# A new order for the last steps of a softmax loop, two copies given to VectorE, and wider head sums in a linear attention

### What does this kernel compute?

```python
h = _layernorm(x, ln1_g, ln1_b)
q, k, v = (h @ Wq), (h @ Wk), (h @ Wv)            # 16 heads of 8
scores = jnp.einsum('bqhd,bkhd->bhqk', q, k) / jnp.sqrt(jnp.float32(Dh))
ctx = jnp.einsum('bhqk,bkhd->bqhd', softmax(scores), v)
x = x + ctx @ Wo
...
def rms_norm_multihead(x, weight):                # linear attention: per head of 8
    return x * jax.lax.rsqrt(jnp.mean(x * x, axis=-1, keepdims=True) + EPS) * weight
Q = rms_norm_multihead((X @ Wq.T).reshape(B, L, H, d), q_norm_w)
V = rms_norm_multihead((X @ Wv.T).reshape(B, L, H, d), v_norm_w)
W = jnp.cumsum(jnp.einsum('blhd,blhe->blhde', K, V), axis=1)
out = jnp.einsum('blhd,blhde->blhe', Q, W)
```

### What was edited?

Of the softmax loop: the last `to_q2` (half 7) and the copy of the third group's `av` go from ScalarE to VectorE, with a semaphore of its own for the first (`last_q2`); `taken_with` corrects the counts of `low_taken` for it. TensorE's steps after 32 are written out: the second-to-last step's scores stand around the first values of the last group, then the turn of the third group, then the last step's two scores, then the other values. Of six filler matmuls at the end one is left (three and three at steps 30 and 32, now one at step 30). `values` waits for its exponentials ahead of both pieces. Of the linear attention: each head sum is formed 8 times over, 128 columns wide instead of 16, and its readers take every eighth column.

```diff
-    LAST_VALUES = tuple(STEPS + 1 + i for i in range(NT))
-    FILL_AT = (STEPS - 2, STEPS)
+    FILL_AT = STEPS - 2
...
-        low_taken = signal("low_taken", HALVES + 2 * STEPS)
+        low_taken = signal("low_taken", HALVES - 1 + 2 * STEPS)
+        last_q2 = signal("last_q2")
...
+        def taken_with(turn):
+
+            return low_taken.at(turn + 1 - (turn > shift_turn(HALVES - 1)))
...
             for t in range(-AHEAD, TURN_AT[-1] + 1):
                 if t + AHEAD < STEPS:
                     row_max(t + AHEAD)
-                if t in TURN_AT:
+                if t in TURN_AT[:-1]:
                     g = TURN_AT.index(t)
                     divide(g, raw[values_turn(g) % 2][:, 0, :], slice(0, NT), g + 1)
+            dve.wait_ge(shift_ps.sem, shift_ps.at())
+            dve.wait_ge(s2_ps.sem, s2_ps.at(2 * PAIRS_IN_HALF * (HALVES - 2)))
+            dve.tensor_copy(q2[:, (HALVES - 1) % 2, :], low[shift_turn(HALVES - 1) % 3][:, :]).then_inc(last_q2.sem, 1)
+            dve.wait_ge(av_part.sem, av_part.at(NT * (NG - 1)))
+            dve.tensor_copy(av_s[:, :], av[:, :]).then_inc(avs_done.sem, 1)
+            divide(NG - 2, raw[values_turn(NG - 2) % 2][:, 0, :], slice(0, NT), NG - 1)
...
             def to_q2(half):
+                if half == HALVES - 1:
+                    return
...
             def take_values(g):
+                if g == NG - 2:
+                    return
...
+                elif turn - 3 == shift_turn(HALVES - 1):
+                    pe.wait_ge(last_q2.sem, last_q2.at())
                 else:
-                    pe.wait_ge(low_taken.sem, low_taken.at(turn - 2))
+                    pe.wait_ge(low_taken.sem, taken_with(turn - 3))
...
             def values(g, i, piece):
-                if piece == 0:
-                    pe.wait_ge(low_taken.sem, low_taken.at(low_turn(8 * g + PAIRS_IN_HALF + i, 1) + 1))
-                    if i == 0 and g > 0:
+                pe.wait_ge(low_taken.sem, taken_with(low_turn(8 * g + PAIRS_IN_HALF + i, 1)))
+                if i == 0 and piece == 0:
+                    pe.wait_ge(v_done.sem, v_done.at())
+                    if g > 0:
                         pe.wait_ge(avs_done.sem, avs_done.at(g))
...
-            for t in range(2, LAST_VALUES[-1] + 1):
-                low_scores = SHIFTED_LAG <= t < STEPS + SHIFTED_LAG
+            for t in range(2, STEPS + 1):
+                low_scores = t >= SHIFTED_LAG
...
-                if t in LAST_VALUES:
-                    values(NG - 1, LAST_VALUES.index(t), 0)
-                    values(NG - 1, LAST_VALUES.index(t), 1)
...
-                if t in FILL_AT:
+                if t == FILL_AT:
                     pe.wait_ge(raw_taken.sem, raw_taken.at(raw_turn(STEPS - 2) + 1))
-                    keep_busy(3, raw[0][:, 1, :])
+                    keep_busy(1, raw[0][:, 1, :])
                 if t in TURN_AT:
                     turn_values(TURN_AT.index(t))
+
+            last = NG - 1
+            scores_shifted(STEPS - 2, 0)
+            values(last, 0, 1)
+            values(last, 0, 0)
+            scores_shifted(STEPS - 2, 1)
+            turn_values(NG - 2)
+            scores_shifted(STEPS - 1, 0)
+            scores_shifted(STEPS - 1, 1)
+            for i in range(1, NT):
+                for piece in range(2):
+                    values(last, i, piece)
...
+        def head_sums(k):
+
+            return sums_bank[k][:, :].rearrange("p (t h d) -> p t h d", h=H, d=DH)[:, :, :, 0]
...
                 for i in range(NT):
-                    last = pe.matmul(sums_bank[k][:, H * i:H * (i + 1)], sq[:, k, i * P:(i + 1) * P], m.head_cols[:, :],
-                                     start=True, stop=True)
+                    last = pe.matmul(sums_bank[k][:, i * P:(i + 1) * P], sq[:, k, i * P:(i + 1) * P],
+                                     wide(m.head_cols[:, :], DH), start=True, stop=True)
```

More of the change, by code:

```diff
@@ L1288, in scores_shifted @@
                 g, half, i, first = step(m)
-                if i == 0 and place == 0:
-                    pe.wait_ge(low_taken.sem, low_taken.at(shift_turn(half) + 1))
+                if i == 0 and place == 0 and half == HALVES - 1:
+                    pe.wait_ge(last_q2.sem, last_q2.at())
+                elif i == 0 and place == 0:
+                    pe.wait_ge(low_taken.sem, taken_with(shift_turn(half)))
                 rows = slice(HC * (first + place), HC * (first + place + 1))
@@ L1297, in values @@
             def values(g, i, piece):
-                if piece == 0:
-                    pe.wait_ge(low_taken.sem, low_taken.at(low_turn(8 * g + PAIRS_IN_HALF + i, 1) + 1))
-                    if i == 0 and g > 0:
+                pe.wait_ge(low_taken.sem, taken_with(low_turn(8 * g + PAIRS_IN_HALF + i, 1)))
+                if i == 0 and piece == 0:
+                    pe.wait_ge(v_done.sem, v_done.at())
+                    if g > 0:
                         pe.wait_ge(avs_done.sem, avs_done.at(g))
-                    elif i == 0:
-                        pe.wait_ge(v_done.sem, v_done.at())
                 queries = slice(piece * S // 2, (piece + 1) * S // 2)
@@ L1832, in inverse_root @@
                 own = slice(0, 1) if k == VALUE else slice(1, 2)
-                sums = sums_bank[k][:, 0:NT * H].rearrange("p (t h) -> p t h", h=H)
+                sums = head_sums(k)
                 dve.wait_ge(root_done.sem, root_done.at(k + 1))
@@ L1930, in roots @@
                 act.wait_ge(sums_ps.sem, sums_ps.at(k + 1))
-                act.activation(root[:, k, :, :], sums_bank[k][:, 0:NT * H].rearrange("p (t h) -> p t h", h=H),
+                act.activation(root[:, k, :, :], head_sums(k),
                                ACT.Sqrt, bias=eps_rms[:, 0:1], scale=1.0 / DH).then_inc(root_done.sem, 1)
```

### Where does the old version spend its time?

How to read it: one execution, slowest core, us unless ns; L and a number is a source line. 1 busy time by engine, 2 the same in 40 slices (tenths; PEclk the granted TensorE clock), 3 DMA queues, 4 the chain that set the end, 5 groups by cost and what they waited for, 6 DMA issues and landing times. The chain is left out here.

```text
span 307.6 us, 6739 instructions; the slowest of 8 cores (305.5 to 307.6 us)
## 1 busy us (share of the span) xinstructions
PE 284.0 (92%) x2678; PEld 160.3 (52%) x2678; DVE 210.3 (68%) x493; ACT 205.8 (67%) x379; POOL 96.3 (31%) x145
## 2 busy tenths in 40 slices
PE   4899987889899999999998998789999998999995
PEld 3637744333333354676784655333333353677775
DVE  6696586699896054986656655499999125787564
ACT  2176114579999747999862212469999954999890
POOL 6217234989994012121122040501010001033111
PEclk9998999999999999999999999999999999999999
DMA  4326930000000000000000000000000000000001
GB/s 104 60 32 134 299 117 1 3 0 2 0 3 0 2 2 1 2 0 2 2 0 3 0 2 4 0 0 2 2 1 2 0 3 0 2 2 0 3 2 34
DMA packets 11666, 6.39 MB, mean 21 GB/s; under 512 B 3146, under 2 KB 10612, under 8 KB 11636
## 3 DMA queue, kind: packets, MB, share of 16 engines
q1 hardware_dynamic: 11636, 5.97, 7.9%
HBM read 5.70 MB, written 0.26 MB: 19 GB/s over the span
## 5 line engine op out<-in xcount | busy, mean ns | idle before, releaser
L1079 DVE TENSOR_REDUCE s_mx<-s_raw 128x2 f32<-128x1024 f32 x64 | 73.7, 1214 | 5.7 <-PE s_raw L1261 5.7
L1165 ACT ACTIVATE s_prob<-s_low 128x512 f32<-128x512 f32 x128 | 66.8, 607 | 4.8 <-PE s_low L1294 4.7
L1605 ACT ACTIVATE e_h_hi<-e_hid,m_b 128x512 bf16<-128x512 f32 x64 | 49.1, 768 | 7.3 <-PE e_hid L1633 6.3
L1509 DVE TENSOR_TENSOR e_h_lo<-e_h_full,e_h_hi 128x512 bf16<-128x512 f32 x50 | 34.0, 691 | 26.2 <-ACT e_h_full L1614 26.0
L1614 ACT ACTIVATE e_h_full<-e_hid,m_b 128x512 f32<-128x512 f32 x64 | 49.2, 769 | 0.0
L1648 PE MATMUL e_yps<-m_w_hi,e_h_hi 128*128 128x128 bf16 x232 | 41.6, 219 | 0.0
L1650 PE MATMUL e_yps<-m_w_hi,e_h_lo 128*128 128x128 bf16 x232 | 41.5, 219 | 0.0
L1649 PE MATMUL e_yps<-m_w_lo,e_h_hi 128*128 128x128 bf16 x232 | 41.5, 219 | 0.0
L1314 PE MATMUL s_av<-s_prob,m_v_wide 128*32 128x256 f32 x448 | 35.7, 390 | 2.9 <-ACT s_av_s L1170 2.7
L1693 POOL TENSOR_TENSOR e_h_lo<-e_h_full,e_h_hi 128x512 bf16<-128x512 f32 x14 | 16.2, 1157 | 70.1 <-ACT e_h_full L1614 70.1
L1294 PE MATMUL s_low<-s_q,s_k 32*128 32x512 bf16 x128 | 32.6, 384 | 0.8 <-ACT s_q L1155 0.7
(11 more groups left out here) (379 smaller groups left out, 537.8 us busy)
## 6 DMA issues: line engine op xcount, KB each, us to landing
w_raw<-in_L_ffn_W SPq DMA_DIRECT2D x16, 256.0 KB, 6.6
m_x<-in_L_attn_x SPq DMA_DIRECT2D x1, 256.0 KB, 3.0
mx_phases<-in_L_attn_pos_phases SPq DMA_DIRECT2D x1, 256.0 KB, 5.3
out_x<-m_x SPq DMA_DIRECT2D x1, 256.0 KB, 2.3
m_w_g<-in_L_attn_Wg SPq DMA_DIRECT2D x1, 128.0 KB, 4.0
mx_w_raw<-in_L_ffn_weight SPq DMA_DIRECT2D x1, 64.0 KB, 2.7
m_w_pv<-in_L_attn_Wpv SPq DMA_DIRECT2D x1, 64.0 KB, 3.4
m_w_mk<-in_L_attn_Wk SPq DMA_DIRECT2D x1, 64.0 KB, 4.1
```

Source lines behind the costliest of these rows:

```text
L1079: dve.tensor_reduce(mx[:, i, h:h + 2], raw[raw_turn(m) % 2][:, :, :], AX.X, ALU.max, negate=True)\
L1165: act.activation(prob[:, prob_slot(g, i) + first + place, :], low[low_turn(m, place) % 3][:, :], ACT.Exp)\
L1509: dve.tensor_tensor(h_lo[:, e % SETS, c, :], h_full[:, c, :], h_hi[:, e % SETS, c, :], ALU.subtract)\
L1605: act.activation(h_hi[:, e % SETS, c, :], hid[n % 4][:, :], ACT.Gelu_apprx_tanh, bias=m.b1[:, e, c:c + 1])
```

### How long did it take before?

| what | value |
|---|---|
| median of 3 runs | 309.67 us (309.65 to 309.96) |
| the profiled execution | 309.63 us, span of its slowest core 307.6 us |
| spans of the cores | 305.5 to 307.6 us |
| TensorE busy | 284.0 us (92%) |
| VectorE busy | 210.3 us (68%) |
| ScalarE busy | 205.8 us (67%) |
| GpSimd busy | 96.3 us (31%) |
| exponentials, x128, both softmax attentions | 66.8 us, mean 607 ns |
| granted TensorE clock, mean of the span | 0.994 |

### What did the forecast say?

TensorE, its gaps nearly closed, was taken to bound the softmax ends. 309.67 us less 2.6 us for two ends plus 0.1 us for wide sums gave 307.2 us; expected 307.1 us, between 306.0 and 308.8 us.

### Did it help?

Change in run time: -0.62%.

The kernel with the change takes 307.89 us against 309.67 us, a ratio of 0.9938 (95% interval 0.9924 to 0.9953). Its profiled execution took 307.89 us, with a span of 305.8 us on its slowest core (303.6 to 305.8 us over the cores) against 307.6 us before.

What follows compares the result with a forecast made beforehand.

Steps and rivals of the forecast that it cites:

- Step 1: End of each softmax attention: removing five of six fillers, about 0.22 us each, takes about 1.1 us off TensorE's queue.
- the term of the end: End of each softmax attention: last value starts about 1.3 us earlier; the stage stands twice, 2.6 us in all.
- the step-by-step drawing: Softmax end drawn at 0.54 us an exponential and 0.43 us a piece of values: last value about 1.3 us earlier.
- Step 2: Softmax end: values copy (0.61 us) and query copy (0.6 us) leave ScalarE, free on idle VectorE; savings overlap with TensorE's.
- Step 3: Attention's end or experts' start: without fillers TensorE pauses, clock falls, some 2 us lost each time, 311 us; slower: 0.07.
- strongest counter-case: Without fillers TensorE pauses, clock falls once per attention's end or experts' start, some 2 us each, 311 us; slower: 0.07.
- Step 4: Linear attention: head sums 128 instead of 16 columns wide cost 0.1 us for both sums and the strided reads.

### Why was the prediction right in its time and wrong about what holds it?

**The cause.** The gain is TensorE's queue at the end of the softmax loop, shorter by five filler matmuls. From the weight load of the last shift to the copy of the last values the end took 9.48 us before and 8.38 us after, in both softmax attentions and on all cores: 2.2 us. With all six fillers in place again and the rest of the change kept, that stretch was 9.40 us and the kernel took 310.06 us, against 309.56 us for the kernel before beside it. So 1.02 us of each 1.10 us go with the fillers. But their removal pays in full only with the other parts: taken out of the kernel before alone, the same five fillers shortened an undisturbed end by 0.43 us (9.05 us), and the other 0.6 us of their share came only with the new order or the moved copies, as below.

**Step 1, the fillers: right in mechanism, the end rated too high.** The prediction took five fillers at about 0.22 us, 1.1 us together, off a bound queue, and expected 1.3 us at each end, 0.2 us more than the fillers' own time. It was 1.10 us: their own time and nothing besides. So the direction and the mechanism were right, and the term of the end was too large by 0.2 us, twice; which stretch of the step-by-step drawing holds the 0.2 us no run shows. One reading in it was wrong: ScalarE's wait of 0.97 us was put down to the fillers. With five fillers gone, the copies on VectorE and the old order kept, that wait was still 0.97 us, and with the new order it became 0.32 and 0.37 us. It belongs to the order of TensorE's steps, and with it an end took only 0.18 us longer, as TensorE ran on with its values through that wait.

**Step 2, the copies taken off ScalarE: right that it does not add, wrong as a part of the gain.** The prediction said that what is saved on ScalarE and on TensorE overlaps, and listed ScalarE's relief by two copies of 0.6 us as a part of the gain. With both copies back on ScalarE and all else changed the end took 8.39 us, the same within 0.01 us. With the old order and the copies on VectorE it took 8.56 us. With neither the new order nor the moved copies, but the fillers gone, it took 9.05 us. Order and copies are two remedies for one wait, and either suffices nearly alone.

**Step 3, the clock: the prediction's strongest counter-case is real, but one part away.** It said that without fillers TensorE might pause, the granted clock fall, and the kernel take 311 us. The changed kernel shows a clock of 1.00 in these stages on all eight cores. The kernel before with only the five fillers removed took 311.51 us: TensorE waited 0.89 us for a score bank behind ScalarE's copy, was busy for 0.45 us of a microsecond, and the granted clock fell to 0.50, that is 1.2 instead of 2.4 GHz, in five of sixteen ends, at 1.53 us each, where the prediction had some 2 us. With wide head sums added it was six of sixteen and 311.77 us. In the kernel before, the fillers covered that wait (no low clock in sixteen ends). Without them the new order alone or the moved copies alone suffice: neither kernel with just one of the two shows a low clock in its sixteen ends. The Trainium skill, in "TensorE: Matmul & The Clock Gate", section "Part 1: The HAM clock gate", says that the clock is at half or full rate and that activity releases the throttle; the fall to 0.50 behind a wait agrees.

**Step 4, the wide head sums: wrong.** This part forms each head sum by matmuls 128 columns wide instead of 16. The prediction booked them as 0.1 us of cost. They cost 0.18 us (the stretch from the first query matmul to the first state matmul is 7.22 instead of 7.04 us), but without them the changed kernel took 310.31 us, a ratio to the kernel before of 1.0025 where the whole change has 0.9938: about 0.0087 x 309.6 = 2.7 us. On one core of eight in its profile the granted clock was 0.50 around the state matmuls and 3.16 us were lost, and the slowest core decides. All its eleven executions had such a core: one or two of eight each time had a mean granted clock of 0.983 over the span, the others 0.993 or more, and in the whole change none was below 0.992. In the kernel before with one filler, two cores of eight fell there with narrow sums and none with wide ones. One core of each had the same low clocks before it and began the linear attention at 169.37 and 169.39 us, and only the one with narrow sums fell. Over five profiled kernels with wide sums the clock fell there on none of forty cores, over three with narrow sums on three of twenty-four. The failed step is that the matmul's width was priced by its duration alone. The same section of the Trainium skill says that the activity window of the clock gate is free-running and does not reset when a kernel starts. That would explain why only some cores are hit, but no run here shows it.

**Step 5, a term nobody had.** Between VectorE's first two statistics of the linear attention a gap of 0.20 us appeared. It stands on every core of every kernel in which VectorE makes the two copies, and in none of the four in which ScalarE makes them. With the copies on ScalarE the rest of the change ran at 307.46 us, a ratio of 0.9935 [0.9910, 0.9960], which this measurement does not tell apart from the change's own. What makes the gap was not found: the second instruction waits for nothing that the profile shows. It goes with the place of the two copies, whatever the fillers, the order and the sums' width. The prediction had the copies cost VectorE nothing on the path; in the softmax loop that held, and one stage later it did not.

**The sum.** Two ends of -1.10 us, +0.18 us and +0.20 us are -1.82 us; measured are -1.78 us. Predicted were -2.6 + 0.1 us. The two ends were rated too high by 0.4 us, and 0.3 us of small costs were missing, so that 307.1 us became 307.89 us.

**What stays open.** Why the kernel before, with the same narrow sums, shows no low clock in the linear attention on any core of its profile. It is no luck of one profile: in 36 executions of it none of 288 cores had a mean granted clock below 0.994. So narrow sums are not enough to bring the clock down; something else that changes with the fillers must come with them, and it was not found. Its timeline up to the first state matmul is the same there as in the changed kernel with narrow sums, but for the 0.20 us gap on VectorE; and the kernel before with one filler had no such gap and did lose its clock there on two cores. The gap alone is therefore not the cause. The wide sums alone, in a kernel otherwise as before, were not tried.

### What carries over to other kernels?

A filler matmul in a bound queue costs its full time, but ask which wait it covers before it goes: here removing five of them alone made the kernel 0.7% slower, and with the wait removed too (by another order of the queue, by copies on an idle engine, or by both) it became 0.5 to 0.65% faster, with the wide sums in place. Judge a small or narrow matmul not only by its duration but by what the clock does behind it, on every core of the profile, since one core out of eight at the low clock sets the time. When a change has several parts, take each one out of the whole: a part that looks like a cost may be what holds the rest.

### What did the runs show of the hardware that was not expected?

- The fall of the clock in the linear attention stands behind windows in which TensorE reads as busy for 2.00 of 2.00 us (169 to 171 us on the core that fell in the changed kernel with narrow sums). The busy column does not warn of it; only the granted clock shows it.
- A fall of the clock cost 1.53 us at an end of the softmax loop (10.58 instead of 9.05 us) and 3.16 us in the linear attention (35.19 instead of 32.03 us), each time by the same amount on every core that it hit, within 0.04 us.
- Eight passes that stream 128 columns instead of 16 took 1.12 us instead of 1.02 us, and the work behind both groups moved by 0.18 us together.
- With two copies more on VectorE in each softmax loop, a later stage began its work 0.20 us later, on every core alike, in all four kernels that had them there.
